# Eight late products moved from VectorE to ScalarE and GpSimd, with sums two groups further behind

## The diff under test

Groups 95, 98, ..., 116 (eight of them) are copied from PSUM to their product slot by ScalarE (`evict`) and multiplied there, in place, by GpSimd; VectorE skips them. A bank counts as free after ScalarE's copy, a product as ready after GpSimd's multiply. There are eight product slots in place of four, and a sum is issued two groups later (`REDUCE_LAG = 5`), which leaves two sums, not one, for the place behind the first part of the top layer. The low parts of chunks 24 to 30 stay on GpSimd but are issued in the order of the groups, among the multiplies.

```diff
--- before.py
+++ after.py
@@ -36,7 +36,9 @@
 SPLIT_RING = 7
 CHUNK_LEAD = 14
 
-PRODUCT_RING = 4
+PRODUCT_RING = 8
+
+REDUCE_LAG = 5
 PROJECT_RING = 3
 GATHER_RING = 4
 FACTOR_RING = 4
@@ -91,7 +93,11 @@
 
 
 GPSIMD_CHUNKS = {18: 22, 19: 23, 20: 24, 21: 25, 22: 26, 23: 27}
-GPSIMD_CHUNKS.update({c: FIELDS - HOT_FIELDS for c in range(24, N_CHUNKS)})
+LATE_CHUNKS = list(range(24, N_CHUNKS))
+
+
+
+POOL_GROUPS = [g for g in range(95, N_GROUPS - 6) if g % 3 == 2]
 
 
 def is_odd(tile):
@@ -213,7 +219,9 @@
         e_lo_made = sem("e_lo_made")
         odd_made = sem("odd_made")
         project_done = sem("project_done")
-        multiply_done = sem("multiply_done")
+        multiply_by_vector = sem("multiply_by_vector")
+        evict_done = sem("evict_done")
+        multiply_by_gpsimd = sem("multiply_by_gpsimd")
         reduce_done = sem("reduce_done")
         z_copied = sem("z_copied")
         h1_summed = sem("h1_summed")
@@ -249,9 +257,30 @@
             return z_sum if m == 1 else turned
 
         def lo_ready(c):
-            by_gpsimd = c in GPSIMD_CHUNKS
-            count = sum((n in GPSIMD_CHUNKS) == by_gpsimd for n in range(c + 1))
+            by_gpsimd = c in GPSIMD_CHUNKS or c in LATE_CHUNKS
+            count = sum((n in GPSIMD_CHUNKS or n in LATE_CHUNKS) == by_gpsimd for n in range(c + 1))
             return (w_lo_by_gpsimd if by_gpsimd else w_lo_by_vector), count
+
+        def by_pool(g):
+
+            return sum(n <= g for n in POOL_GROUPS)
+
+        def bank_read(g):
+
+            if g in POOL_GROUPS:
+                return evict_done, by_pool(g)
+            return multiply_by_vector, g + 1 - by_pool(g)
+
+        def product_ready(g):
+            if g in POOL_GROUPS:
+                return multiply_by_gpsimd, by_pool(g)
+            return multiply_by_vector, g + 1 - by_pool(g)
+
+        def factors_of(g):
+            first, second = sorted(tile[2] for tile in GROUPS[g])
+            if first == second:
+                return factors[:, first : first + 1, :].to_broadcast([P, 2, BATCH])
+            return factors[:, first : second + 1 : second - first, :]
 
         def raw_ready(c):
             return w_loaded[c % RAW_RING], 16 * (c // RAW_RING + 1)
@@ -350,6 +379,24 @@
                         if fields_before == 2 * n + f + 1:
                             split_weights_lo(c)
 
+            def multiply(g):
+                for tile in GROUPS[g]:
+                    if is_odd(tile):
+                        pool.wait_ge(odd_made, 4 * (tile[3] + 1))
+                    else:
+                        pool.wait_ge(factor_made, tile[3] + 1)
+                pool.wait_ge(evict_done, by_pool(g))
+                nc.gpsimd.tensor_tensor(
+                    product[:, g % PRODUCT_RING, :, :], product[:, g % PRODUCT_RING, :, :], factors_of(g), ALU.mult
+                ).then_inc(multiply_by_gpsimd, 1)
+
+            for g in range(N_GROUPS):
+                for c in CHUNK_AT[g]:
+                    if c in LATE_CHUNKS:
+                        split_weights_lo(c)
+                if g in POOL_GROUPS:
+                    multiply(g)
+
             for done, (low, whole, high) in enumerate(
                 [(w1_lo, w1_sb[:], w1_hi), (w2_lo, w2_sb[:], w2_hi)]
                 + [(z_lo[:, t, :], z[:, t, :], z_hi[:, t, :]) for t in range(Z_TILES - 1)]
@@ -371,7 +418,7 @@
                 act.wait_ge(turn_done, m + 1)
                 if m >= FACTOR_RING:
                     old = m - FACTOR_RING
-                    act.wait_ge(multiply_done, last_group(False, old) + 1 if old >= 1 else 1)
+                    act.wait_ge(*product_ready(last_group(False, old) if old >= 1 else 0))
                     act.wait_ge(e_lo_made, old + 1)
                     act.wait_ge(odd_made, 4 * (old // 2 + 1))
                 nc.scalar.activation(factor_of(m), bank_of(m)[:], ACT.Copy).then_inc(factor_made, 1)
@@ -384,7 +431,7 @@
 
                 act.wait_ge(factor_made, 2 * quad + 2)
                 if quad >= 1:
-                    act.wait_ge(multiply_done, last_group(True, quad - 1) + 1)
+                    act.wait_ge(*product_ready(last_group(True, quad - 1)))
                 low, high = slice(0, EMBED), slice(EMBED, P)
                 ab, cd = factor_of(2 * quad), factor_of(2 * quad + 1)
                 if quad % 2 == 0:
@@ -393,6 +440,14 @@
                     halves = ((0, low, ab[high]), (0, high, cd[high]), (1, low, ab[low]), (1, high, cd[high]))
                 for k, half, source in halves:
                     nc.scalar.activation(factors[half, ODD_SLOTS[k], :], source, ACT.Copy).then_inc(odd_made, 1)
+
+            def evict(g):
+                if g >= PRODUCT_RING:
+                    act.wait_ge(reduce_done, (g - PRODUCT_RING) // 2 + 1)
+                act.wait_ge(project_done, g + 1)
+                nc.scalar.activation(
+                    product[:, g % PRODUCT_RING, :, :], projected[:, g % PROJECT_RING, :, :], ACT.Copy
+                ).then_inc(evict_done, 1)
 
             def copy_z(t):
                 act.wait_ge(reduce_done, min(BATCHES, Z_TILE_STEPS * (t + 1)))
@@ -420,8 +475,10 @@
                     copy_odd(quad)
                 for c in CHUNK_AT[g]:
                     split_weights_hi(c)
+                if g in POOL_GROUPS:
+                    evict(g)
                 for t in range(Z_TILES - 1):
-                    if g == 2 * (Z_TILE_STEPS * (t + 1) - 1) + 3:
+                    if g == 2 * (Z_TILE_STEPS * (t + 1) - 1) + REDUCE_LAG:
                         copy_z(t)
             act.wait_ge(mlp_loaded, 16 * MLP_LOADS)
             split_mlp_hi(w1_hi, w1_sb[:], 3)
@@ -481,17 +538,12 @@
                         dve.wait_ge(odd_made, 4 * (tile[3] + 1))
                     else:
                         dve.wait_ge(factor_made, tile[3] + 1)
-                first, second = sorted(tile[2] for tile in GROUPS[g])
-                if first == second:
-                    factor = factors[:, first : first + 1, :].to_broadcast([P, 2, BATCH])
-                else:
-                    factor = factors[:, first : second + 1 : second - first, :]
                 if g >= PRODUCT_RING:
                     dve.wait_ge(reduce_done, (g - PRODUCT_RING) // 2 + 1)
                 dve.wait_ge(project_done, g + 1)
                 nc.vector.tensor_tensor(
-                    product[:, g % PRODUCT_RING, :, :], projected[:, g % PROJECT_RING, :, :], factor, ALU.mult
-                ).then_inc(multiply_done, 1)
+                    product[:, g % PRODUCT_RING, :, :], projected[:, g % PROJECT_RING, :, :], factors_of(g), ALU.mult
+                ).then_inc(multiply_by_vector, 1)
 
             dve.wait_ge(pool_made, 1)
             make_hot_numbers(0)
@@ -505,9 +557,10 @@
             for g in range(N_GROUPS):
                 for m in LOWERED_AT[g]:
                     split_lo(m)
-                multiply(g)
+                if g not in POOL_GROUPS:
+                    multiply(g)
                 for c in CHUNK_AT[g]:
-                    if c not in GPSIMD_CHUNKS:
+                    if c not in GPSIMD_CHUNKS and c not in LATE_CHUNKS:
                         split_weights_lo(c)
 
             dve.wait_ge(mlp_loaded, 16 * MLP_LOADS)
@@ -588,7 +641,7 @@
                     pe.wait_ge(e_lo_made, tile[0] // 2 + 1)
                 pe.wait_ge(*lo_ready(g // CHUNK_GROUPS))
                 if g >= PROJECT_RING:
-                    pe.wait_ge(multiply_done, g - PROJECT_RING + 1)
+                    pe.wait_ge(*bank_read(g - PROJECT_RING))
                 c, col = divmod(g * P, CHUNK_COLS)
 
                 for k, (w, e) in enumerate(((w_hi, e_hi), (w_lo, e_hi), (w_hi, e_lo))):
@@ -604,7 +657,8 @@
 
             def reduce(batch):
                 t, step = divmod(batch, Z_TILE_STEPS)
-                pe.wait_ge(multiply_done, 2 * batch + 2)
+                for g in (2 * batch, 2 * batch + 1):
+                    pe.wait_ge(*product_ready(g))
                 if batch == 0:
                     pe.wait_ge(factor_made, 2)
                     pe.wait_ge(e_hi_made, 2)
@@ -660,12 +714,13 @@
                     else:
                         look_up_hot(HOT_COUPLES.index(m))
                 project(g)
-                if g % 2 == 1 and g >= 3:
-                    reduce((g - 3) // 2)
+                if g % 2 == 1 and g >= REDUCE_LAG:
+                    reduce((g - REDUCE_LAG) // 2)
 
             pe.wait_ge(mlp_lo_made, 2 + Z_TILES - 1)
             add_to_h1(0, range(Z_TILES - 1))
-            reduce(BATCHES - 1)
+            for batch in range((N_GROUPS - REDUCE_LAG + 1) // 2, BATCHES):
+                reduce(batch)
             add_to_h1(1, range(Z_TILES - 1))
             pe.wait_ge(last_z_lo_made, 1)
             add_to_h1(0, [Z_TILES - 1])
```

## What the kernel has to compute

```python
e = jnp.stack([tbl_0[ids[:, 0]], tbl_1[ids[:, 1]], ...], axis=1)   # 512 x 32 x 64
p = inputs[:, ids_x, :]
q = inputs[:, ids_y, :]
pw = jnp.einsum('bpi,pij->bpj', p, w)          # w: 496 x 64 x 64
out = jnp.einsum('bpj,bpj->bp', pw, q)         # 512 x 496
h = jnp.concatenate([z, dense_ctx], axis=1)    # 512 x 512
h = jnp.maximum(h @ W_top1 + b_top1, 0.0)      # 512
h = jnp.maximum(h @ W_top2 + b_top2, 0.0)      # 256
y = h @ W_top3
```

## Baseline

| | |
|---|---|
| median of three runs | 237.37 us (236.53 to 238.42) |
| profiled execution: its time, and its span | 238.11 us, 236.3 us |
| busy: PE, DVE, ACT, POOL (of the span) | 221.6 us (94%), 185.9 us (79%), 66.2 us (28%), 142.5 us (60%) |
| busy in 180 to 190 us: PE, DVE, ACT, POOL | 10.00, 8.80, 2.42, 2.54 us |
| a multiply on DVE, 128x1024 (x124) | 1216 ns |
| a copy of PSUM on ACT, 128x512 (x15) | 598 ns |
| a low part of a weight chunk on POOL, 128x512 (x13) | 1331 ns |
| the four matmuls of a sum, late, start to the start of the next projection | 206.13 - 205.13 = 1.00 us |

### One profiled run, no edit

How to read it: one execution, slowest core, us unless ns; L and a number is a source line. 1 busy time by engine, 2 the same in 40 slices (tenths; PEclk the granted TensorE clock), 3 DMA queues, 4 the chain that set the end, 5 groups by cost and what they waited for, 6 DMA issues and landing times.

```text
span 236.3 us, 4189 instructions
## 1 busy us (share of the span) xinstructions
PE 221.6 (94%) x1516; PEld 111.4 (47%) x1516; DVE 185.9 (79%) x188; ACT 66.2 (28%) x110; POOL 142.5 (60%) x141
## 2 busy tenths in 40 slices
PE   7995996898997999999999999999999999999995
PEld 7942433343442444444444445544445444555782
DVE  0898409488995989899999989899889989984632
ACT  2106306225404312333062050180202064300221
POOL 3777777777777777777778848888223022950000
PEclk9999599799997999999999999999999999999999
DMA  5933412122381332222224212222100000000000
GB/s 156 394 124 84 136 35 67 32 68 67 103 306 34 72 72 69 72 71 68 73 67 108 67 34 57 60 61 68 44 0 3 0 3 0 0 4 0 3 0 0
DMA packets 10117, 15.84 MB, mean 67 GB/s; under 512 B 2913, under 2 KB 3041, under 8 KB 9970
## 3 DMA queue, kind: packets, MB, share of 16 engines
q1 hardware_dynamic: 5938, 10.86, 14.6%
q0 software_dynamic: 3584, 3.68, 7.6%
q10 hardware_dynamic: 576, 1.05, 1.5%
HBM read 15.57 MB, written 0.00 MB: 66 GB/s over the span
## 4 chain that ended last, share of the span: by engine, by line
PE 56%; POOL 21%; issue 11%; DVE 7%; DMA 3%; ACT 1%; DVEq 0%; POOLq 0%
PE projected L597 28%; POOL rows L344 21%; PE z_sum L616 18%; PE projected L628 6%; DVE product L492 5%; PE turned L562 2%; DMA ids_sb<-in_ids 2%; DMA rows<-in_tbl,ids_sb 2%; PE turned L628 1%; DVE e_lo L474 1%; PE z_sum L682 1%; DVE w_lo L464 1%; ACT w_hi L366 0%; ACT w_raw L438 0%; DVE y L547 0%
## 5 line engine op out<-in xcount | busy, mean ns | idle before, releaser
L492 DVE TENSOR_TENSOR product<-projected,factors 128x1024 f32<-128x1024 f32 x124 | 145.8, 1216 | 29.7 <-ACT factors L377 15.4
L344 POOL DMA_INDIRECT rows<-in_tbl,ids_sb x112 | 112.6, 1005 | 36.0 <-issue 32.2
L616 PE MATMUL z_sum<-product,selector 128*32 128x512 f32 x496 | 67.8, 619 | 2.9 <-DVE product L492 2.4
L597 PE MATMUL projected<-e_hi,w_hi 64*128 64x512 f32 x248 | 57.8, 461 | 5.9 <-DVE e_lo L474 5.6
L597 PEld LDWEIGHTS projected<-e_hi,w_hi 64*128 64x128 f32 x248 | 24.1, 188 | 58.9 <-issue 49.8
L597 PE MATMUL projected<-e_lo,w_hi 64*128 64x512 f32 x248 | 50.4, 398 | 0.0
L597 PE MATMUL projected<-e_hi,w_lo 64*128 64x512 f32 x248 | 50.3, 398 | 0.0
L377 ACT ACTIVATE factors<-turned 128x512 f32<-128x512 f32 x15 | 9.0, 598 | 94.9 <-PE turned L562 85.7
L328 POOL TENSOR_TENSOR w_lo<-w_raw,w_hi 128x512 fp32r<-128x512 f32 x13 | 17.2, 1331 | 23.0 <-ACT w_hi L366 22.9
L597 PEld LDWEIGHTS projected<-e_lo,w_hi 64*128 64x128 f32 x248 | 24.2, 189 | 5.4
L597 PEld LDWEIGHTS projected<-e_hi,w_lo 64*128 64x128 f32 x248 | 24.3, 190 | 2.2
(11 more groups left out here) (51 smaller groups left out, 109.2 us busy)
## 6 DMA issues: line engine op xcount, KB each, us to landing
w_raw<-in_weights SPq DMA_DIRECT2D x31, 256.0 KB, 2.6
rows<-in_tbl,ids_sb POOLq DMA_INDIRECT x112
z<-in_hot_ids ACTq DMA_DIRECT2D x4, 256.0 KB, 6.1
w_sb<-in_tbl SPq DMA_DIRECT2D x4, 256.0 KB, 6.5
w_sb<-in_w SPq DMA_DIRECT2D x1, 1024.0 KB
w_sb<-in_w SPq DMA_DIRECT2D x1, 512.0 KB
ids_sb<-in_ids SPq DMA_DIRECT2D x1, 64.0 KB, 3.9
z<-in_dense SPq DMA_DIRECT2D x4, 8.0 KB
```

What stands on the lines that cost most here:

```text
L344: nc.gpsimd.indirect_dma_start(rows_of(m)[:, b, f * EMBED : (f + 1) * EMBED], None, tables[field], bass.IndirectOffsetOnAxis(ap=ids_sb[:, ...
L492: nc.vector.tensor_tensor(product[:, g % PRODUCT_RING, :, :], projected[:, g % PROJECT_RING, :, :], factor, ALU.mult).then_inc(multiply_do ...
L597: last = nc.tensor.matmul(projected[:, g % PROJECT_RING, bank, :], w[half, c % SPLIT_RING, col : col + P], e[half, GROUPS[g][f][0] // 2, : ...
L616: last = nc.tensor.matmul(z_sum[32 * quadrant : 32 * quadrant + 32, :], selector[:, step, :], product[:, tile // 2 % PRODUCT_RING, tile % ...
```

## Expected

The prediction took TensorE as the bound where the change acts, with program order at the end deciding. It summed 7.2 + 1.0 + 2 - 1 = 9.2 us on 237.4, giving 246.6 us, range 242.5 to 250.0.

## Measured

New time over old: 1.033, so slower.

The kernel after took 244.38 us (median of 4 runs, 243.53 to 244.96), that before 237.19 us in the same session: a ratio of 1.033 (95% interval 1.029 to 1.037), 7.2 us slower. The profiled execution after took 244.49 us with a span of 242.4 us, 6.1 us longer than the span before; the profiled execution before, at 238.11 us, lay 0.9 us above its median.

What follows compares the result with a forecast made beforehand.

Steps and rivals of the forecast that it cites:

- Order at the end: ScalarE and GpSimd before the top layer: rounding and 10.8 us of low parts wait behind group 116, ending near 221.1.
- How late the top layer starts: Start of the top layer on TensorE: wants the low parts at 213.90, gets them near 221.1, so 7.2 us late.
- The stall itself: TensorE ahead of the top layer: stands idle for seven microseconds, waiting for GpSimd's low parts.
- the sum that the longer lag leaves for behind the stall: TensorE at the top layer: one more sum is left behind the wait for the low parts, costing about 1.0 us.
- The gain of the longer lag: TensorE before the last groups: sums waited 2.4 us in all for products; the longer lag may win about 1 us.
- The half clock after the stall: TensorE behind the stall: comes back from idling at half clock, which should cost another 2 us.
- Freeing VectorE gains almost nothing: Last groups, where products are moved: TensorE is the bound and VectorE only follows, so freeing it gains almost nothing.
- The way to the other side: End of the kernel: low parts hide behind the last sums, no stall opens, product waits go, giving 235.5 us.

## Review

### Why the prediction was right, and which terms were off

**The main cause.** The change is slower because two moved products, those of groups 113 and 116, stand in the queues of ScalarE and GpSimd ahead of the rounding and the low parts of W_top1, W_top2 and z, which the top layer waits for. TensorE stood still for 6.9 us in front of the top layer, and came out of it at half clock. With only those two products given back to VectorE the kernel took 235.73 us in place of 244.38 (ratios to the kernel before of 0.993 and 1.033).

**Order at the end, forecast as the deciding point: right.** The forecast followed each engine's program order from the eviction of group 116 through the half-copies, the rounding of W_top1 and 10.8 us of low parts, and gave 16.4 us from the projection of 116 to the last low part (204.65 to 221.1). The trace has 16.2 us (200.06 to 216.27): eviction 1.02 us where 1.1 were estimated, product 2.40 where 2.5 were. With the rounding of W_top1 put ahead of that eviction the stall fell from 6.9 to 4.8 us, just the 2.07 us that GpSimd had waited for it. The Trainium skill, "PSUM — Partial Sum Buffer", section "Engine vs sequencer instructions", states that the queues of ScalarE, VectorE and GpSimd are strictly first in, first out. The trace agrees: ScalarE stood idle for 3.46 us ahead of the eviction of group 116 while the rounding stood behind it; put ahead, it ran in that idle time.

**How late the top layer starts: too large.** The forecast said 7.2 us later than before; in the two profiles it is 2.43 us (216.33 against 213.90). The stall itself was sized right, seven microseconds forecast and 6.9 us measured. The step that failed is where the chain begins, and with it when TensorE comes to the stall. Group 116 was taken to be projected as late as before, at 204.65, with 1 us of gain elsewhere; it was evicted from 200.06 on, 4.6 us earlier. One microsecond of that is a slip of counting: the sum that the longer lag leaves for behind the stall is no longer ahead of it, and so brings group 116 forward; the forecast charged it behind and did not credit it ahead. Most of the rest arose in the first 80 us, long before any product is moved: the projection of group 24 already began at 73.06 us and not at 77.12. TensorE waited 0.6 us for products and not 2.4, but 6.9 us and not 5.6 for the low parts of the embeddings, so 0.5 us less in all; and its clock was cut for less time, as the granted clock (third number from the end) of two stretches shows, before and after:

```profile
22.00:30.00 8.00, 6.84 (x24) 3.26 (x26) 3.32 (x5) 3.55 (x6) 6.00 (x7) 0.57 0.54 156
...
72.00:78.00 6.00, 4.91 (x26) 2.21 (x28) 3.53 (x4) 4.09 (x7) 4.61 (x5) 0.72 0.21 40
```

```profile
22.00:30.00 8.00, 6.02 (x26) 3.06 (x28) 4.15 (x6) 4.35 (x8) 6.17 (x7) 0.79 0.49 140
...
72.00:78.00 6.00, 5.79 (x46) 2.55 (x48) 6.00 (x7) 4.04 (x7) 4.48 (x6) 1.00 0.30 70
```

A mean of 0.57 over 8 us is 6.9 us at half clock, 0.79 is 3.4 us; 0.72 over 6 us is 3.4 us. After, the two stretches hold 6.9 us less at half clock, which is at most 3.4 us of work. The first of the two goes with the lag: with the lag at 3 and no product moved, the stretch from 22 to 30 us was again at 0.57, and in the six profiles with the lag at 5 it was at 0.79 five times and at 1.00 once. The second does not: from 72 to 78 us, with no product moved, the lag of 3 had 1.00 and the lag of 5 had 0.75. So a part of the lead is chance: the profiled execution before was granted a mean clock of 0.971, while 22 of 26 other executions of the same kernel were granted 0.978 or more, and 0.007 of 236 us is 1.7 us.

**The gain of the longer lag: forecast as 1 us, measured as about 2.** With lag and slots kept and no product moved, the kernel took 235.52 us against 237.46 before, a ratio of 0.990 (0.985 to 0.995). With eight slots, the lag back at 3 and no product moved it took 237.94 us, 1.005 of the 236.84 us before in that session, so the gain is the lag's. That it comes from the waits for products, as forecast, is not shown: in the profile with lag and slots and no product moved these were down to 0.4 us from 2.4, but the waits for the low parts of the embeddings had grown from 5.6 to 6.9 us and those for table rows from 1.7 to 2.8 us. What the lag wins by stays open.

**The half clock after the stall: forecast as 2 us, measured as 2.7.** The nine matmuls and two sums behind the stall took 6.84 us at a mean clock of 0.57. With TensorE multiplying an identity 28 times during the stall the clock stayed at 1.00 and they took 4.15 us; whether the whole kernel gains by it is not shown, as its median was 243.05 us with runs from 241.89 to 245.50. The 2 us had no sum behind them, and the rows read for them show less than was read: after 1.68 us of idling the first four transposes took 0.66 us, as they do at full clock (0.66 us at 188.12 us in the same trace), and only what came behind them was slow (a sum of 1.93 us, against 1.07 at full clock). In the stall of the kernel after, the granted clock was 1.00 from 209.4 to 212.0 us and 0.50 from there to the end of the stall, so TensorE did come back at half clock.

**Freeing VectorE gains almost nothing: right.** With six products moved and no stall the kernel took 235.73 us, with none moved 235.52 us. In the profiles TensorE's lead does not grow where the products are moved: the projection of group 92, ahead of them all, began at 167.14 us after and 171.69 before, that of group 123 at 207.56 and 212.11, 4.55 us earlier both times. VectorE only waits more for projections, 19.9 us after against 14.1 before.

**The sum.** The forecast was 246.6 us, 9.2 us slower; it was 244.38, 7.2 us slower and inside the range. Its direction rests on a mechanism that was right; that it lay within the range although the start of the top layer was missed by 4.8 us rests also on the width of the range, 7.5 us. The runs add up: with no product moved the ratio is 0.990, and the stall of 6.9 us and the 2.7 us of half clock are 0.040 of 237.19 us, which gives 1.030, where 1.033 was measured. The way to the other side that was named, low parts hidden behind the last sums at 235.5 us, is what the kernel with six moved products does (235.73 us): its condition, the rounding of W_top1 ahead of group 116, came about by ending the moved products at group 110.

### What to carry to other kernels

Before moving work to an engine that has time, look at what that engine does next for somebody else: a late item in its queue holds all behind it, and here two products of 2.4 us, which were not needed on the bound engine's path, made 10.6 us of low parts end 6.9 us after TensorE wanted them. If items are moved at all, leave the last ones where they were; here the six early ones cost nothing, and won nothing either. And when an item is shifted from ahead of a wait to behind it, count it on both sides.

### What was not expected of the hardware

GpSimd's products and VectorE's did not disturb each other. VectorE's multiply takes 1216 ns on average before and after, and none took more than 1226 ns. GpSimd's eight products lie between 2391 and 2402 ns although VectorE multiplied at the same time. The Trainium skill, "SBUF — State Buffer", section "Who interferes with whom", states that a VectorE instruction with at most one input in SBUF, outside its two-port modes, does not contend with GpSimd; here VectorE's other input is in PSUM, and the trace agrees.

How early TensorE got to the end varied between kernels whose program is the same up to group 95, although the lead over the kernel before had stopped changing by then: with the lag at 5 the last sum ahead of the top layer started at 208.36, 208.45, 209.18, 210.44, 210.54 and 211.18 us in six profiles. That scatter is as large as the terms of 1 to 3 us, which is why they are read from stages and from ratios, not from the difference of two spans.
